# A new set of positions in five engines' instruction orders, on one core: attention and a gated feed-forward layer

## What was changed

Only the tables of positions change; every operation, tile, buffer and semaphore stays. Positions modulo 1024 give the place in the round. Of the diff, the rows of TensorE (`T0` to `O1`, `MAX_AT`, `EXP_PE_AT`, `AV_AT`, `M_AT`), of GpSimd (`MASK_AT`, `normalize`, the splits) and of the chain of the reciprocals are shown.

```diff
 AT = {
...
-    "load_x": 463, ... "T0": 598, "T1": 656, ... "QA": 749, "QA+": 750, "QB": 760, "QB+": 762, "KA": 959, "KA+": 969, "KB": 983, "KB+": 985,
+    "load_x": 373, ... "T0": 652, "T1": 656, ... "QA": 709, "QA+": 713, "QB": 714, "QB+": 722, "KA": 978, "KA+": 980, "KB": 1047, "KB+": 1065,
-    "V0": 846, "V0+": 884, "V1": 880, "V1+": 926, ... "K0": 1054, "K0+": 1056, "K1": 1181, "K1+": 1203,
+    "V0": 755, "V0+": 823, "V1": 824, "V1+": 969, ... "K0": 1071, "K0+": 1193, "K1": 1190, "K1+": 1199,
-    "R0": 1336, "R0+": 1337, "R1": 1498, "R1+": 1510, ... "F0": 1502, "F0+": 1612, "F1": 1616, "F1+": 1620,
+    "R0": 1247, "R0+": 1250, "R1": 1416, "R1+": 1419, ... "F0": 1503, "F0+": 1513, "F1": 1641, "F1+": 1644,
-    "gather0": 2648, "gather1": 3046, "recip": 3098, "spread": 3209, "spread_read": 3431, "normalize": 3193,
+    "gather0": 2585, "gather1": 2781, "recip": 3190, "spread": 3012, "spread_read": 3074, "normalize": 3391,
-    "attn_hi": 3301, "attn_lo": 3228, "O0": 3386, "O0+": 3430, "O1": 3432, "O1+": 3433, "read_O0": 3398,
+    "attn_hi": 3405, "attn_lo": 3397, "O0": 3353, "O0+": 3361, "O1": 3407, "O1+": 3409, "read_O0": 3498,
...
 MAX_AT = [
-    [1420, 1436, 1439, 1471, 1483, 1515, 1583, 1590, 1606, 1679, 1688, 1696],
+    [1480, 1483, 1518, 1558, 1603, 1610, 1658, 1674, 1684, 1701, 1721, 1729],
...
-M_AT = [[1806], [2027], [2323], [2521]]
+M_AT = [[1765], [2008], [2265], [2519]]
...
 EXP_PE_AT = [
-    [1900, 1915, 1928, 1943, 1949, 1985, 1990, 1996, 2033, 2035, 2044, 2064],
+    [1886, 1913, 1971, 1972, 2009, 2040, 2061, 2063, 2067, 2074, 2077, 2097],
...
-MASK_AT = [[2128, 2143, 2155, 2198], [2228, 2237, 2261, 2285], [2297, 2653, 2656, 2737], [2985, 3087, 3107, 3128]]
-AV_AT = [[2037, 2041, 2149, 2340], [2418, 2455, 2483, 2487], [2608, 2761, 2820, 2825], [2869, 2910, 2954, 2955]]
-COPY_AT = [[2391], [2589], [2853], [2989]]
+MASK_AT = [[2001, 2041, 2128, 2149], [2340, 2371, 2606, 2648], [2696, 2760, 2772, 2777], [2817, 2879, 2905, 2980]]
+AV_AT = [[2062, 2126, 2206, 2209], [2240, 2306, 2498, 2501], [2598, 2732, 2733, 2740], [2834, 2966, 2976, 2982]]
+COPY_AT = [[2348], [2478], [2852], [2925]]
```

More of the change, by code:

```diff
@@ L42 @@
 AT = {
[3 rows of a table removed]
-    "rope_QA": 679, "rope_QB": 812, "rope_KA": 953, "rope_KB": 1033, "rope_add_q": 1032, "split_q": 832,
-    "split_q_lo": 1043, "load_q": 869, "rope_add_k": 1135, "split_k": 1134, "split_k_lo": 1138, "load_k": 1437,
[4 rows of a table removed]
-    "gather0": 2648, "gather1": 3046, "recip": 3098, "spread": 3209, "spread_read": 3431, "normalize": 3193,
-    "attn_hi": 3301, "attn_lo": 3228, "O0": 3386, "O0+": 3430, "O1": 3432, "O1+": 3433, "read_O0": 3398,
-    "read_O1": 3480, "store": 3707,
[3 rows of a table added]
+    "rope_QA": 874, "rope_QB": 909, "rope_KA": 1121, "rope_KB": 1161, "rope_add_q": 781, "split_q": 869,
+    "split_q_lo": 946, "load_q": 853, "rope_add_k": 1254, "split_k": 1261, "split_k_lo": 1334, "load_k": 1246,
[4 rows of a table added]
+    "gather0": 2585, "gather1": 2781, "recip": 3190, "spread": 3012, "spread_read": 3074, "normalize": 3391,
+    "attn_hi": 3405, "attn_lo": 3397, "O0": 3353, "O0+": 3361, "O1": 3407, "O1+": 3409, "read_O0": 3498,
+    "read_O1": 3523, "store": 3472,
 }
 MAX_AT = [
[4 rows of a table removed]
[4 rows of a table added]
 ]
 TURN_AT = [
[4 rows of a table removed]
-]
-M_AT = [[1806], [2027], [2323], [2521]]
-HIGH_AT = [[1830], [2140], [2330], [2627]]
-LOW_AT = [[1838], [2091], [2269], [2563]]
-SEND_AT = [[1661, 1704], [2039, 2254], [2471, 2509], [2545, 2639]]
[4 rows of a table added]
+]
+M_AT = [[1765], [2008], [2265], [2519]]
+HIGH_AT = [[1768], [1919], [2380], [2508]]
+LOW_AT = [[1983], [2144], [2410], [2695]]
+SEND_AT = [[1678, 1702], [1842, 1851], [2318, 2357], [2500, 2506]]
 EXP_PE_AT = [
[4 rows of a table removed]
[4 rows of a table added]
 ]
 EXP_AT = [
[4 rows of a table removed]
-]
-MASK_AT = [[2128, 2143, 2155, 2198], [2228, 2237, 2261, 2285], [2297, 2653, 2656, 2737], [2985, 3087, 3107, 3128]]
-AV_AT = [[2037, 2041, 2149, 2340], [2418, 2455, 2483, 2487], [2608, 2761, 2820, 2825], [2869, 2910, 2954, 2955]]
-COPY_AT = [[2391], [2589], [2853], [2989]]
[4 rows of a table added]
+]
+MASK_AT = [[2001, 2041, 2128, 2149], [2340, 2371, 2606, 2648], [2696, 2760, 2772, 2777], [2817, 2879, 2905, 2980]]
+AV_AT = [[2062, 2126, 2206, 2209], [2240, 2306, 2498, 2501], [2598, 2732, 2733, 2740], [2834, 2966, 2976, 2982]]
+COPY_AT = [[2348], [2478], [2852], [2925]]
 GROUP_TABLES = (MAX_AT, TURN_AT, M_AT, HIGH_AT, LOW_AT, SEND_AT, EXP_PE_AT, EXP_AT, MASK_AT, AV_AT, COPY_AT)
```

## The computation

```python
xn = _layernorm(x)                                  # x: (32, 512, 256)
Q, K, V = xn @ Wq.T + bq, xn @ Wk.T + bk, xn @ Wv.T + bv
Q, K = _rope(split_heads(Q)), _rope(split_heads(K)) # 16 heads of 16
scores = where(causal, einsum('bhqd,bhkd->bhqk', Q, K) / sqrt(16), -1e9)
attn = softmax(scores) @ split_heads(V)
attn = merge_heads(attn) @ Wo.T + bo
xr = mu_r * xn + (1 - mu_r) * xn_prev               # xn_prev: one token earlier
xk = mu_k * xn + (1 - mu_k) * xn_prev
ffn = sigmoid(xr @ W_r.T) * (square(relu(xk @ W_k.T)) @ W_v.T)
out = x + attn + ffn
```

## Where the time went without the edit

| | before |
|---|---|
| median of 3 runs | 2122.54 us (2119.14 to 2124.25) |
| the profiled execution, own time | 2115.99 us |
| its span | 2114.3 us |
| TensorE matmul busy (PE) | 1941.9 us, 92% |
| TensorE weight load busy (PEld) | 1323.8 us, 63% |
| VectorE busy (DVE) | 1413.7 us, 67% |
| ScalarE busy (ACT) | 1159.1 us, 55% |
| GpSimd busy (POOL) | 1092.0 us, 52% |
| mean granted TensorE clock | 0.953 |

### Its profile

How to read it: one execution, slowest core, us unless ns; L and a number is a source line. 1 busy time by engine, 2 the same in 40 slices (tenths; PEclk the granted TensorE clock), 3 DMA queues, 4 the chain that set the end, 5 groups by cost and what they waited for, 6 DMA issues and landing times.

```text
span 2114.3 us, 40436 instructions
## 1 busy us (share of the span) xinstructions
PE 1941.9 (92%) x13956; PEld 1323.8 (63%) x13956; DVE 1413.7 (67%) x5046; ACT 1159.1 (55%) x2346; POOL 1092.0 (52%) x977
## 2 busy tenths in 40 slices
PE   1799999999999999999999999999999999999984
PEld 1666666666666666666666666666666666666652
DVE  5477667766667776666766666776666676666660
ACT  1265555655556555555555555555555555555552
POOL 3355554555655555556455555555555545555532
PEclk9999999999999999999999999999999999999987
DMA  1434444344544343444434444434354443344411
GB/s 60 94 86 91 103 99 104 81 91 88 110 100 103 86 100 78 102 98 102 105 81 91 88 103 108 103 80 98 77 111 97 103 96 89 80 100 98 102 44 42
DMA packets 134674, 194.00 MB, mean 92 GB/s; under 512 B 22568, under 2 KB 75944, under 8 KB 134472
## 3 DMA queue, kind: packets, MB, share of 16 engines
q1 hardware_dynamic: 134472, 191.42, 41.3%
HBM read 52.83 MB, written 17.83 MB: 33 GB/s over the span
## 4 chain that ended last, share of the span: by engine, by line
PE 61%; DMA 17%; DVE 6%; ACT 6%; POOL 4%; issue 3%; SPq 3%; POOLq 0%; ACTq 0%; DVEq 0%
PE unit_ps L377 25%; DMA rec<-rscratch 12%; PE av_ps L452 10%; PE exp_ps L438 10%; PE max_ps L422 7%; PE unit_ps L368 7%; POOL num L733 4%; DMA rscratch<-sums 2%; DMA sums<-av_sb 2%; ACT p_first L507 2%; DVE max_ps L587 2%; ACT xa_hi L534 2%; SPq L322 2%; DVE rot L623 1%; DVE tmp L623 1%
## 5 line engine op out<-in xcount | busy, mean ns | idle before, releaser
L587 DVE CUSTOM_DVE_ANT_0 max_ps<-max_ps,causal 128x128 f32<-128x128 f32 (+3 forms) x2048 | 957.7, 515 | 445.3 <-PE max_ps L422 439.3
L438 PE MATMUL exp_ps<-q_stack,k_stack 64*128 64x256 f32 (+2 forms) x2048 | 545.8, 377 | 19.0 <-ACT p_second L507 14.8
L422 PE MATMUL max_ps<-k_stack,q_stack 62*128 62x256 f32 (+2 forms) x2048 | 542.1, 376 | 7.6 <-issue 5.1
L438 PEld LDWEIGHTS exp_ps<-q_stack,k_stack 64*128 64x128 f32 x2048 | 301.5, 189 | 187.8 <-ACT p_first L507 48.5
L422 PEld LDWEIGHTS max_ps<-k_stack,q_stack 62*128 62x128 f32 x2048 | 298.8, 191 | 185.8 <-issue 91.4
L507 ACT ACTIVATE p_first<-exp_ps 128x512 f32<-128x512 f32 x512 | 285.7, 599 | 228.9 <-PE exp_ps L438 225.4
L507 ACT ACTIVATE p_second<-exp_ps 128x384 f32<-128x384 f32 x512 | 229.9, 489 | 193.6 <-PE exp_ps L438 190.0
L587 DVE DVE_READ_ACCUMULATOR2_ANT mx<- 128x1 f32 x2048 | 286.6, 140 | 0.0
L693 POOL TENSOR_SCALAR_AFFINE_SELECT p_first<-p_first 128x512 f32<-128x512 f32 x128 | 81.3, 635 | 384.8 <-ACT p_first L507 384.8
L507 ACT ACTIVATE p_third<-exp_ps 128x512 f32<-128x512 f32 x256 | 144.2, 590 | 84.5 <-PE exp_ps L438 84.4
L710 POOL TENSOR_TENSOR parts<-rot,parts 128x1024 fp32r<-128x1024 f32 x64 | 152.7, 2386 | 58.8 <-ACT parts L546 58.8
(11 more groups left out here) (137 smaller groups left out, 4596.3 us busy)
## 6 DMA issues: line engine op xcount, KB each, us to landing
q_stack<-parts SPq DMA_DIRECT2D x192, 256.0 KB, 5.0
k_stack<-parts SPq DMA_DIRECT2D x192, 256.0 KB, 7.9
x_in<-in_x SPq DMA_DIRECT2D x32, 512.0 KB, 3.8
y<-in_x SPq DMA_DIRECT2D x32, 512.0 KB, 3.8
num<-av_sb SPq DMA_DIRECT2D x256, 64.0 KB
rec<-rscratch SPq DMA_DIRECT2D x32, 512.0 KB
out_x<-y SPq DMA_DIRECT2D x32, 512.0 KB, 2.9
q_stack<-negm_hi SPq DMA_DIRECT2D x128, 8.0 KB
```

The source lines that it names most:

```text
L422: last = nc.tensor.matmul(max_ps[:, t % MAX_BANKS, 2 * P * a:2 * P * a + keys], q_stack[par][rows, slot, P * qt:P * qt + P], k_stack[par][ ...
L438: last = nc.tensor.matmul(exp_view(u)[:, h, :], k_stack[par][rows, slot, P * kt:P * kt + P], q_stack[par][rows, slot, q0:S], start=True, s ...
L587: last = nc.vector.tensor_tensor_reduce(out=max_ps[:, t % MAX_BANKS, col:col + keys], in0=max_ps[:, t % MAX_BANKS, col:col + keys], in1=ca ...
```

## Expected

The prediction took TensorE to bound the kernel, its matmuls busy 92% of the span, with gains only from its waits and time lost between operations. Sum: 2122 − 50 − 38 + 25, about 2060 us, between 2000 and 2125.

## On the chip

Slower: a run takes 3.3% more time than it did.

The changed kernel took 2191.39 us (2187.84 to 2199.08, 4 runs) against 2123.39 us of the kernel before: a ratio of 1.0326, with a 95% interval of 1.0288 to 1.0363.

A forecast was written before the change was run, and what follows sets the result against it.

The forecast's parts named there:

- the first term: TensorE's wait for the last mask of a group, behind GpSimd's product: most of its 72.4 us goes, minus 50 us.
- 8.29 us for the product's wait: GpSimd, order before: the product waits 8.29 us for the spread-out reciprocals, then runs 2.35 us, ahead of the mask.
- The allowance for new waits: New waits that the new order makes, for banks, masks or the one DMA queue: 25 us allowed.
- The way to the other side: Product awaits DMA ahead of an urgent mask, shared banks add waits: 1 us more a round, some 2150 us; slower 0.16.
- the two shared banks: Part of the way to a slower kernel: they make the product wait at the closer pairs of linear layers.
- The term of the changes of shape: TensorE's array: 56 changes a round before, 48 after, each costing 0.1 to 0.2 us; minus 25 to 50, taken as 38.

## Afterwards

### Why the prediction failed

The forecast was 2060 us, between 2000 and 2125, from three terms: 50 us less of the wait behind GpSimd's product with the reciprocals, 38 us less for fewer changes of the array's shape, and 25 us more for new waits. Measured were 2191.39 us.

**The main cause** is the order of the one DMA queue, at two places. First, the change put the 32 KB write of the softmax reciprocals right behind six 256 KB loads of q. In the medians of all rounds the write was issued 2.7 us after the reciprocals were ready instead of at once, it landed in 5.6 us instead of 1.5, and the product that needs them started 17.3 us after they were ready instead of 9.6. TensorE waited 100.5 us for a mask that stands behind this product on GpSimd. Second, the 8 KB sends of row maxima, which had followed six loads of k by 9.8 us, followed them by 0.9 us (medians), and TensorE waited 63.6 us for them. That is 164.1 us where 72.4 us had been. With the write alone moved ahead of the loads of q the kernel took 2086.95 us and the first wait was gone; with the loads of k alone moved behind the sends it took 2042.4 us and the second was all but gone. Each gives back more than the 68 us that the change had cost. Neither is the queue's order of the kernel before, and no run gave that kernel a new order of the queue, so what it would gain from one stays open.

**The step that failed** is the first term, the 50 us: "by my count of the tables there are some 5 us more TensorE work between the end of one batch's attention and the mask that the product holds up. I expect most of the wait to go". It compared TensorE's work on one side and took the chain on the other, from reciprocals to product, as fixed. The count was about right: the chain less the mean wait is what other work covers, 7.3 us before (9.6 less 2.3) and some 14 us after (17.3 less 3.4), an estimate. That would have covered the old chain. But the chain grew by 7.8 us, and the wait rose from 72.4 to 100.5 us. The sum holds for the moves in the queue too: a chain of 14.4 us with the write moved ahead left no wait for that mask, one of 15.4 us with the loads of k moved left 41.8 us, 1.4 us each. The tables showed the longer chain: in the places of a round the loads of q stand at 869 before and 853 after, and the write moved from 137 of the round behind, with a gather and a send between (998 and 1015), to 964, right behind them. The prediction also took 8.29 us for the product's wait; that is the read from issue to landing, of which GpSimd was idle 4.56 us.

**The allowance for new waits** was 25 us, too small: the wait for the row maxima alone is 63.6 us. The DMA queue was named as a place for them, but only as a word in that allowance.

**The way to the other side**, given with some 2150 us, had half of the mechanism: the product still waits for its DMA ahead of a mask that TensorE needs at once. Its other half, the two shared banks, shows no such wait in the trace. That the product's place on GpSimd alone was to blame is refuted: with the product moved behind that mask the kernel took 2201.78 us, and TensorE waited 128.6 us for exponentials that stood behind ScalarE's copy of the same late product. A later place for both was not tried.

**The term of the changes of shape**, 56 a round before and 48 after, held as far as it can be seen. Counted in the two traces, the matmuls change shape 1773 times before and 1521 times after. In the round looked at a change still costs 0.20 us between starts instead of 0.12 ahead of it. TensorE's matmul time fell by 26.1 us although its clock was granted less (0.928 against 0.953). With the loads of k moved, TensorE idled 161.9 us, near the 172.4 us before, and its matmul time was 66.5 us under that before. The low clock explains at most 32 us of that, an estimate: at two levels, 0.953 of 2114.3 us and 0.967 of 2037.3 us make 199 and 134 us at half speed, and some 64 us fewer save at most half of that. So 34 us or more come from the order of the matmuls, beside 38 forecast. No run changed the number of shape changes alone, so this is argued, not shown. The Trainium skill says on the page "TensorEngine Tiling (Array Packing)", section Key Properties, that changing the tiling mode drains TensorE; the longer spacing at the changes looked at, 0.20 us for 0.12, agrees.

On the order of the queue the Trainium skill says, on the page "DMA: Bandwidth & Descriptors", section Queues, rings and completion order, that each DMA engine takes the descriptors of a ring in order. The runs agree: the same 32 KB write took 5.6 us behind the loads and 1.4 us ahead of them.

### What to carry to other kernels

When a diff reorders several engines, count both sides of each wait: the work that covers it, and the chain that it waits for, its DMA issues included. Here a small transfer that others wait for landed 5.6 us after its issue behind large ones in the same queue, 1.4 us ahead of them, so look first at what the new order puts ahead of every small transfer. A wait of an engine on its neighbour can be one on what the neighbour waits for; moving the neighbour's operation then only renames it, as it did here.

### What was not expected of the hardware

The size of the queue's effect: 32 KB took 1.4 us with nothing large ahead and 5.6 us behind 1.5 MB, and 8 KB of row maxima were waited for until 9.4 us after their issue shortly behind the read and the loads of k, against 4.7 us with the read moved well ahead (medians of the rounds in which TensorE waited for them). In the round shown two waits of 2.3 us each, close together, were followed by a clock of 1.2 GHz until about 1038, in which 256-column matmuls started 0.21 us apart instead of 0.12; the single wait of the kernel before was followed by the low clock as well. And two moves that gave 104 and 149 us alone gave 90 us together.
